# State-space stage of a decoder: four chunks' states side by side on 128 partitions, one scan, and a convolution whose bias ScalarE lays down first

## The diff under test

The state projection's weights are padded from 16 to 32 columns, and chunk g's states go to partitions 32g to 32g+31 of one PSUM bank, by matmuls on different column groups of TensorE. One bias add and one scan over 128 partitions then serve the four chunks, in place of four of each on 16 partitions. The outputs are made by matmuls on four row groups of TensorE, each with 32 input partitions, into the four banks B(g). Each of these two sets of four matmuls signals once, at its end, and starts when all four chunks are there. The constants are laid out four times over the partitions to suit.

In the convolution ScalarE first writes x + conv_b (Identity with a bias) for the pair, between its squares and its logarithms. VectorE then adds the four taps in the order 3, 2, 1, 0 positions back, and the last of them writes x itself; the separate bias add on VectorE is gone. The four semaphores kept_reloaded become one.

```diff
--- before.py
+++ after.py
@@ -56,7 +56,7 @@
 CENTERS = [("center", P), ("mean", P)]
 REST = [("cos", SEQ), ("sin", SEQ), ("head_mask", HEADS // 2), ("ones_of", 48), ("heads_of", G * P),
         ("x0_v", P), ("x0_o", P), ("f_w2", HID),
-        ("s_in", 2 * P), ("s_xp", STATE), ("s_D", P), ("s_out", P), ("s_m1", 2 * P), ("s_m2", 2 * P),
+        ("s_in", 2 * P), ("s_xp", 32), ("s_D", P), ("s_out", P), ("s_m1", 2 * P), ("s_m2", 2 * P),
         ("x1_q", P), ("x1_k", P), ("x1_v", P), ("x1_o", P),
         ("m_gate", 32), ("m_gbias", EXPERTS), ("m_iota", EXPERTS), ("m_sel", 4 * P), ("m_w1", HID), ("m_w2", HID)]
 WCOL, _n = {}, 0
@@ -194,7 +194,7 @@
         spilled, y_kept, prep_loaded = sem("spilled"), sem("y_kept"), sem("prep_loaded")
         x_freed = [sem(f"x_freed{g}") for g in range(G)]
         x_reloaded = [sem(f"x_reloaded{g}") for g in range(G)]
-        kept_reloaded = [sem(f"kept_reloaded{g}") for g in range(G)]
+        kept_reloaded = sem("kept_reloaded")
         x_ready = sem("x_ready")
         centered, squared, var_done, ln_logged, rstd_done = map(
             sem, ["centered", "squared", "var_done", "ln_logged", "rstd_done"])
@@ -250,7 +250,7 @@
 
         sdec = sb("ssm_decay", CHP)
         slog = sb("ssm_decay_log", 1)
-        ln_shifted, conv_step, e_cleared = map(sem, ["ln_shifted", "conv_step", "e_cleared"])
+        ln_shifted, conv_base, conv_step, e_cleared = map(sem, ["ln_shifted", "conv_base", "conv_step", "e_cleared"])
         s_in, silu_done, z_done, s_u, u_ready, s_scanned, s_y, y_gated, s_out, m_up, m_gelu, m_down, m_sum = map(
             sem, ["s_in", "silu_done", "z_done", "s_u", "u_ready", "s_scanned", "s_y", "y_gated", "s_out", "m_up",
                   "m_gelu", "m_down", "m_sum"])
@@ -362,12 +362,12 @@
                 sp.wait_ge(x_ready, ev(last, "conv", g))
                 sp.dma_start(spare_(g), x_(g)).then_inc(x_freed[g], 16)
                 sp.sem_inc(x_reloaded[g], 16)
-                sp.sem_inc(kept_reloaded[g], 16)
+                sp.sem_inc(kept_reloaded, 16)
             for i in range(HALVES):
                 if i < last:
                     for g in range(G):
                         sp.wait_ge(x_ready, ev(i, "mlp", g))
-                        sp.dma_start(xin_(g), keep_dram[:, g * CH:(g + 1) * CH]).then_inc(kept_reloaded[g], 16)
+                        sp.dma_start(xin_(g), keep_dram[:, g * CH:(g + 1) * CH]).then_inc(kept_reloaded, 16)
                     sp.wait_ge(x_ready, ev(i, "attn1", G - 1))
                     for g in range(G):
                         sp.dma_start(spare_(g), res_dram[:, g * CH:(g + 1) * CH]).then_inc(x_reloaded[g], 16)
@@ -1310,13 +1310,17 @@
                     pe.wait_ge(ln_shifted, shifted_at(i, "lns", g))
                     nc.tensor.matmul(to(g), W("s_in")[:, P * step:P * step + P], seqs("hp", g),
                                      start=True, stop=True).then_inc(s_in, 1)
-            for g in range(G):
-                pe.wait_ge(silu_done, one(i, g))
-                nc.tensor.matmul(A(g)[0:STATE, :], W("s_xp"), flat("m0", g), start=True, stop=True).then_inc(s_u, 1)
-            for g in range(G):
-                pe.wait_ge(z_done, one(i, g))
-                pe.wait_ge(s_scanned, one(i, g))
-                nc.tensor.matmul(B(g), W("s_D")[0:STATE, :], seqs("nu", g)[0:STATE], start=True, stop=True).then_inc(s_y, 1)
+            pe.wait_ge(silu_done, one(i, G - 1))
+            for g in range(G):
+                m = nc.tensor.matmul(A(0)[32 * g:32 * g + 32, :], W("s_xp"), flat("m0", g), start=True, stop=True,
+                                     tile_position=(0, 32 * g))
+            m.then_inc(s_u, 1)
+            pe.wait_ge(z_done, one(i, G - 1))
+            pe.wait_ge(s_scanned, i + 1)
+            for g in range(G):
+                m = nc.tensor.matmul(B(g), W("s_D")[32 * g:32 * g + 32, :], seqs("nu", 0)[32 * g:32 * g + 32],
+                                     start=True, stop=True, tile_position=(32 * g, 0))
+            m.then_inc(s_y, 1)
             for g in range(G):
                 pe.wait_ge(y_gated, one(i, g))
                 nc.tensor.matmul(A(g), W("s_out"), flat("m0", g), start=True, stop=True).then_inc(s_out, 1)
@@ -1334,7 +1338,11 @@
                 nc.tensor.matmul(A(g), W("s_m2")[:, P:2 * P], flat("m1", g), start=False, stop=True).then_inc(m_down, 1)
 
         def ssm_scalar(act, i):
-            norm_scalar(act, i, "ln1")
+            for pair in HALF:
+                square_scalar(act, i, "ln1", pair)
+                for g in pair:
+                    nc.scalar.activation(flat("m0", g), x_(g), ACT.Identity, bias=W("conv_b")).then_inc(conv_base, 1)
+                rstd_scalar(act, i, "ln1", pair)
             norm_scalar(act, i, "lns")
             for g in range(G):
                 act.wait_ge(s_in, two(i, 0, g))
@@ -1357,39 +1365,33 @@
             nc.vector.memset(per["E"][:, :].rearrange("p (b t) -> p b t", t=PAD)[:, :, 0:1], 0.0).then_inc(e_cleared, 1)
 
             def conv_at(step, g):
-                return i * (4 * G) + (g // 2 * 8 + step * 2 + g % 2 + 1)
+                return i * (3 * G) + (g // 2 * 6 + step * 2 + g % 2 + 1)
 
             for two in HALF:
                 norm_vector(dve, i, "ln1", W("ln1_w"), two)
                 shift_vector(dve, i, "ln1", two)
-                for back in range(4):
+                for back in (3, 2, 1, 0):
                     for g in two:
-                        if back:
-                            dve.wait_ge(conv_step, conv_at(back - 1, g))
-                            n = SEQ - back
-                            acc = by_seq(flat("m0", g))[:, :, back:SEQ]
-                            nc.vector.scalar_tensor_tensor(acc, seqs("hp", g)[:, :, 0:n], W(f"conv{3 - back}"), acc,
-                                                           ALU.mult, ALU.add).then_inc(conv_step, 1)
+                        n = SEQ - back
+                        acc = by_seq(flat("m0", g))[:, :, back:SEQ]
+                        if back == 3:
+                            dve.wait_ge(ln_shifted, shifted_at(i, "ln1", g))
+                            dve.wait_ge(conv_base, one(i, g))
                         else:
-                            dve.wait_ge(ln_shifted, shifted_at(i, "ln1", g))
-                            nc.vector.scalar_tensor_tensor(by_seq(flat("m0", g)), seqs("hp", g), W("conv3"),
-                                                           by_seq(x_(g)), ALU.mult, ALU.add).then_inc(conv_step, 1)
-                for g in two:
-                    dve.wait_ge(conv_step, conv_at(3, g))
-                    nc.vector.tensor_scalar(x_(g), flat("m0", g), W("conv_b"), None, ALU.add).then_inc(x_ready, 1)
+                            dve.wait_ge(conv_step, conv_at(2 - back, g))
+                        out = acc if back else by_seq(x_(g))
+                        nc.vector.scalar_tensor_tensor(out, seqs("hp", g)[:, :, 0:n], W(f"conv{3 - back}"), acc,
+                                                       ALU.mult, ALU.add).then_inc(conv_step if back else x_ready, 1)
             norm_vector(dve, i, "lns", W("lns_w"))
             shift_vector(dve, i, "lns")
             dve.wait_ge(e_cleared, i + 1)
-            for g in range(G):
-                dve.wait_ge(s_u, one(i, g))
-                nc.vector.tensor_scalar(seqs("E", g)[0:STATE], by_seq(A(g)[0:STATE, :]), W("xp_b")[0:STATE, :], None,
-                                        ALU.add).then_inc(u_ready, 1)
-            for g in range(G):
-                dve.wait_ge(u_ready, one(i, g))
-                nc.vector.tensor_tensor_scan(padded("nu", g)[0:STATE], sdec[0:STATE, :], padded("E", g)[0:STATE], 0.0,
-                                             ALU.mult, ALU.add).then_inc(s_scanned, 1)
-            for g in range(G):
-                dve.wait_ge(s_y, one(i, g))
+            dve.wait_ge(s_u, i + 1)
+            nc.vector.tensor_scalar(seqs("E", 0), by_seq(A(0)), W("xp_b"), None, ALU.add).then_inc(u_ready, 1)
+            dve.wait_ge(u_ready, i + 1)
+            nc.vector.tensor_tensor_scan(padded("nu", 0), sdec[:, :], padded("E", 0), 0.0,
+                                         ALU.mult, ALU.add).then_inc(s_scanned, 1)
+            dve.wait_ge(s_y, i + 1)
+            for g in range(G):
                 nc.vector.tensor_tensor(flat("m0", g), B(g), flat("m1", g), ALU.mult).then_inc(y_gated, 1)
             for g in range(G):
                 dve.wait_ge(s_out, one(i, g))
@@ -1412,7 +1414,7 @@
                 dve.wait_ge(m_down, one(i, g))
                 nc.vector.scalar_tensor_tensor(flat("m2", g), A(g), W("m_b2"), x_(g), ALU.add, ALU.add).then_inc(m_sum, 1)
             for g in range(G):
-                dve.wait_ge(kept_reloaded[g], i * 16 + 16)
+                dve.wait_ge(kept_reloaded, i * (G * 16) + G * 16)
                 dve.wait_ge(m_sum, one(i, g))
                 nc.vector.tensor_tensor(x_(g), flat("m2", g), xin_(g), ALU.add).then_inc(x_ready, 1)
 
```

(8 more changed lines are left out.)

## What the kernel has to compute

```python
def _L1_attn_ref(x, ...):
    xn = _ln(x, ln1_w, ln1_b)
    xc = depthwise_conv(xn, conv_w, taps=4, causal)      # per channel
    x = x + xc + conv_b
    residual = x
    xn = _ln(x, lns_w, lns_b)
    xp, z = split(xn @ in_w + in_b, 2)
    xp, z = silu(xp), sigmoid(z)
    u = xp @ xp_w + xp_b                                 # 128 -> 16
    decay = exp(-exp(A_log))                             # 16
    h = decay * h + u_t                                  # scan over the tokens
    y = (einsum('sbn,nd->sbd', hs, D) * z) @ out_w + out_b
    x = residual + y
    ...                                                  # ln2, MLP
```

## Where the time went without the edit

| | before |
|---|---|
| median of 3 runs | 1918.59 us (1916.66 to 1918.78) |
| the profiled execution: its own time / its span | 1916.64 / 1914.7 us |
| PE busy | 1617.3 us (84%) |
| DVE busy | 1243.3 us (65%) |
| ACT busy | 1139.3 us (60%) |
| POOL busy | 161.5 us (8%) |
| mean granted TensorE clock | 0.931 of full |
| chain that ended last | PE 53%, DVE 20%, issue 13%, ACT 10%, POOL 3% |

### Profiler output for the unedited kernel

One profiled execution on the slowest core, in us unless ns is written; L12 is line 12 of the kernel. 1 busy time (PEld: TensorE's weight loads), 2 busy tenths in 40 slices (PEclk: granted clock), 3 DMA queues, 4 the chain that ended last, 5 costly groups with the idle time before them and its releaser, 6 DMA issues.

```text
span 1914.7 us, 26060 instructions
## 1 busy us (share of the span) xinstructions
PE 1617.3 (84%) x9064; PEld 755.1 (39%) x9064; DVE 1243.3 (65%) x1959; ACT 1139.3 (60%) x1994; POOL 161.5 (8%) x116
## 2 busy tenths in 40 slices
PE   4888887797799997689888779779999779788978
PEld 1333333354445542233333326445554225443543
DVE  6898885585655426699888568555543659534953
ACT  4777765365477764377776536557776346534653
POOL 0000000272000000000000037100000003000300
PEclk8999998999799998799999889889999799999999
DMA  4000000000000003000000000000000000100000
GB/s 155 1 18 1 19 1 0 1 2 2 1 1 1 1 12 113 1 1 18 6 13 1 0 1 2 1 0 1 1 1 21 23 23 2 45 23 1 2 1 23
DMA packets 7761, 25.79 MB, mean 13 GB/s; under 512 B 848, under 2 KB 1104, under 8 KB 6992
## 3 DMA queue, kind: packets, MB, share of 16 engines
q1 hardware_dynamic: 7632, 24.07, 3.5%
HBM read 18.83 MB, written 4.19 MB: 12 GB/s over the span
## 4 chain that ended last, share of the span: by engine, by line
PE 53%; DVE 20%; issue 13%; ACT 10%; POOL 3%; DVEq 0%; DMA 0%; ACTq 0%; POOLq 0%; SPq 0%
PE banks_upper L1084 7%; PE banks_upper L288 6%; PE banks_lower L283 5%; DVE b_m L520 4%; PE banks_upper L939 3%; PE banks_upper L399 2%; DVE b_mx L565 2%; ACT b_rs L298 2%; PE banks_lower L1100 2%; PE banks_upper L740 2%; PE banks_upper L941 2%; PE banks_lower L727 2%; PE banks_lower L1453 2%; ACT b_rs L301 2%; PE banks_lower L399 2%
## 5 line engine op out<-in xcount | busy, mean ns | idle before, releaser
L399 PE MATMUL banks_lower<-b_m,layer_weights 128*128 128x512 f32 x448 | 229.0, 642 | 65.7 <-DVE b_m L520 63.0
L283 PE MATMUL banks_lower<-x,wts 128*128 128x512 f32 x288 | 162.4, 693 | 66.8 <-DVE x L611 26.6
L1161 ACT ACTIVATE b_vs<-banks_upper 128x512 f32<-128x512 f32 x256 | 139.5, 600 | 106.2 <-PE banks_upper L941 105.8
L293 ACT ACTIVATE b_sq<-banks_lower 128x512 f32<-128x512 f32 x144 | 83.3, 595 | 181.1 <-PE banks_lower L283 181.1
L288 PE MATMUL banks_upper<-b_sq,wts 128*128 128x512 f32 x288 | 147.5, 636 | 22.8 <-ACT b_sq L293 22.8
L399 PEld LDWEIGHTS banks_lower<-b_m,layer_weights 128*128 128x128 f32 x448 | 85.6, 199 | 194.2 <-DVE b_m L520 104.5
L1084 PE MATMUL banks_upper<-b_vs,b_m 128*64 128x512 f32 x512 | 138.8, 616 | 0.5
L298 ACT ACTIVATE b_rs<-banks_upper,wts 128x512 f32<-128x512 f32 x144 | 98.9, 687 | 51.1 <-PE banks_upper L288 51.1
L283 PEld LDWEIGHTS banks_lower<-x,wts 128*128 128x128 f32 x288 | 56.7, 213 | 159.0 <-DVE x L611 41.4
L520 DVE SCALAR_TENSOR_TENSOR b_m<-b_sq,layer_weights,b_hp 128x512 f32<-128x512 f32 x160 | 110.1, 747 | 0.0
L837 POOL TENSOR_TENSOR b_m<-b_m,b_sq 128x512 f32<-128x512 f32 x8 | 9.9, 1273 | 1045.2 <-DVE b_sq L872 1045.2
(11 more groups left out here) (291 smaller groups left out, 3475.3 us busy)
## 6 DMA issues: line engine op xcount, KB each, us to landing
layer_weights<-layer_w SPq DMA_DIRECT2D x8, 836.5 KB, 5.5
context<-ctxT SPq DMA_DIRECT2D x4, 1024.0 KB, 8.8
wts<-w SPq DMA_DIRECT2D x1, 2300.0 KB, 13.7
x_in<-xT SPq DMA_DIRECT2D x8, 256.0 KB, 6.1
outT<-x SPq DMA_DIRECT2D x8, 256.0 KB, 2.1
kept<-x_in SPq DMA_DIRECT2D x4, 256.0 KB, 2.4
residual<-x SPq DMA_DIRECT2D x4, 256.0 KB, 2.1
b_kp<-x SPq DMA_DIRECT2D x4, 256.0 KB, 2.3
```

Of the source, the lines that this page charges most:

```text
L283: nc.tensor.matmul(A(g), W("center"), x_(g), start=True, stop=True).then_inc(centered, 1)
L293: nc.scalar.activation(flat("sq", g), A(g), ACT.Square).then_inc(squared, 1)
L399: return nc.tensor.matmul(out, lwt[l % 2][:, LW[name]:LW[name] + P], rhs, start=start, stop=stop)
L1161: nc.scalar.activation(h_(n), banks[4 + n % 3][:, :], ACT.Gelu).then_inc(gelu_done, 1)
```

## Forecast, written ahead of the run

A chain across engines sets the stage's time: VectorE through the convolution, then TensorE and VectorE alternating. Gains of 1.6 and 5.3 us make 6.9 per half, 13.8 in two: 1918.6 - 13.8 = 1904.8, say 1905 us, range 1900 to 1912.

## On the chip

Faster: a run takes 0.81% less time than it did.

The change made the kernel faster: 1901.84 us median of 10 runs (1898.49 to 1913.13) against 1918.64 us of 10 runs before (1916.24 to 1919.78). The ratio is 0.9919, 95% interval 0.9903 to 0.9935. The profiled execution took 1899.22 us.

The account below looks back on a forecast made before the run.

Parts of the forecast that it names:

- the convolution: Convolution stretch: bias pass leaves VectorE, 1.74 us per half; with ScalarE's delay and earlier centring about 1.6 us per half gained.
- the output projection: End of the stage: with all eight passes at the lower clock it lasts 6.8 us instead of 5.77.
- a later stage that the forecast took as fixed: After the stage: the loop's later waits look fixed, so no loss or gain was counted there.
- the overlap of column groups: State projection: matmuls on different 32-column groups overlap, so it takes some 1.1 us instead of 3.61; row groups expected alike.
- The start of the output projection: State to output projection: terms sum to 5.8 us instead of 12.25, so the output projection starts about 6.4 us sooner.
- the states' outputs at the lower clock: States' outputs by four row groups: some 2.0 us at the lower clock, where the eight passes took 6.64.
- its two ways to a slower kernel: Groups running one after another, and ScalarE's new function needing tables swapped ahead of the logarithm: about 1924 us; slower 0.03.
- matmuls one after another: States' part, groups not overlapping: output projection at 766.7, about +0.4 us per half after the convolution's gain.
- Its 1924 us for that case: Whole kernel if groups ran one after another and ScalarE swapped tables ahead of the logarithm: about 1924 us; slower 0.03.
- ScalarE's new passes: Convolution: two passes of about 0.6 us per pair; first pair's logarithm pushed some 0.4 us, second pair's hidden.

## Looking back

### Why the forecast held, and which of its steps did not

The forecast was 1905 us, 13.8 less than before; 1901.8 was measured, 16.8 less. The direction and the sum held. Two of the steps did not: the convolution was to give 3.2 us and gave 0.3, and the output projection was to lose 2.1 us and gained 4.1. Together with 2.5 us lost in a later stage that the forecast took as fixed these errors partly cancelled; that the total came as near as it did is in part luck.

**Main cause: the matmuls of the states overlap in groups.** With four 32-column groups the state projection's eight passes took 1.07 us in place of 3.61, and with four 32-row groups those of the outputs took 1.14 in place of 6.64. With the same layout of the states, one bias add and one scan, but whole-array matmuls on weights padded with zeros, the kernel took 1913.7 us, where the changed kernel took 1903.6 on the same chip: the overlap is worth 10.1 of some 15.8 us. The remaining 5.6 us came with all the rest of the change: one bias add in 0.75 us for four in 3.23, one scan in 1.24 us for four in 4.61 (a scan over 128 partitions costs what one over 16 did, 1.21 us), and a later stretch at another clock. Without the overlap the fewer instructions brought the output projection only 0.3 us forward (12.0 us after the state projection in place of 12.25), since four instructions had run partly behind the matmuls and one has to wait for all of them; 2.1 us per half came from the output projection, 3.70 us at full clock in place of 5.77. The groups with four adds and four scans left as they were have not been run, so how much the two are worth apart is not known. The forecast took the overlap of column groups from attention's matmuls and assumed it for row groups; both are confirmed. The Trainium skill, page "TensorEngine Tiling (Array Packing)", section "Key Properties", says that different tiles of the array can do weight loads and matmuls in parallel. The trace agrees, with 3.4 times the pace of the whole-array form (3.60 over 1.07 us).

**The start of the output projection: right, slightly low.** It was to come 6.4 us sooner per half; it came 7.0 us sooner (5.24 us after the state projection in place of 12.25). Most of the difference is one term: the forecast put the states' outputs at the lower clock (2.0 us); they ran at the upper one (1.14 us). Neither of its two ways to a slower kernel came about: the groups overlapped, and no table load stands between ScalarE's new passes and its logarithms. For matmuls one after another it put the output projection at 766.7 us; its own terms (3.6, 0.8, 1.2, 6.6 and 0.7 us after 753.4) give 766.3, and whole-array matmuls measured 12.0 us after the state projection. Its 1924 us for that case does not follow from the terms that it gives.

**The length of the output projection: wrong sign.** It was to grow from 5.77 to 6.8 us, all passes at the lower clock. It shrank to 3.70 us, as the granted clock stood at 1.00 from 753.9 to 761.8 us where it had been 0.65 over the same work before. That is 4.1 us in both halves on the gaining side, in place of 2.1 on the other, and the main reason that the result lies below the forecast. The failed step was to carry the clock of the old stretch over to the new one. Full clock there is not certain: with the states' part alone, one profiled half of four had all eight passes at the lower clock, in 6.78 us. With three unused matmuls ahead of the last pair's centring in the norm behind the convolution, one half of two had 5.40 us. What decides it was not tried.

**The convolution: wrong.** Moving the bias to ScalarE was to give 1.6 us per half. VectorE's part did become 1.75 us shorter, and ScalarE's new passes cost the first pair only 0.1 us, where 0.4 was forecast. But with this part of the change alone the kernel took 1919.3 us against 1919.35 before (ratio 0.9996, 0.9986 to 1.0005), and with the states' part alone it gained about as much as with both (0.9913 beside 0.9907 in one series; 0.9939 in another, in which the changed kernel was not run). In the traces with the states' part as changed, the whole stage took 44.5 us in four halves of four with the new convolution, and with the old one 44.6 in three of four (46.1 in the fourth, whose output projection ran wholly at the lower clock). The gain was given back in the norm that follows, where TensorE subtracts the mean (the centring) and makes the variance for one pair of chunks and then for the other. Before, the first pair's centring ran at the lower clock, 3.28 us for four passes, hidden behind VectorE's taps, and the last pair's centring and variance at full, 1.98 us each. After, the first ran in 1.98 us, where it helps nobody, and the last two in 2.80 us each, where VectorE waits for them: 1.6 us per half. The forecast counted only VectorE's instructions and left out TensorE's clock behind them. That the lower clock there depends on TensorE's idle time ahead of it is shown by filling it: with three unused matmuls in the gap of 3.5 us the last pair's centring and variance took 1.98 us again in both halves, the stretch from the start of the stage up to the state projection 31.7 in place of 34.7 us, and the kernel 1895.7 us. The swap does not come every time: of the eight profiled halves with the new convolution and no filling, six had it. In the other two, one with the convolution's part alone and one with whole-array matmuls, the lower clock stayed on the hidden centring, and the stretch took 31.7 and 31.6 us.

**Given back later.** In the profiled execution 2.5 us were lost in the second loop, in slower matmuls behind gaps of unchanged length: 1.7 us in the MLP's first projection (5.40 in place of 3.70 us) and 0.9 us up to the end of the attention behind it, whose first scores took 1.98 in place of 1.09 us. The forecast had taken the later stages as fixed. The same 5.40 and 1.98 us stand in the second profile of the changed kernel, and neither with the convolution's part alone (one profile) nor with the states' part alone (two) nor with the gap filled (one), which all have 3.70 and 1.09; with whole-array matmuls in place of the groups the MLP's first projection took 5.40. So the loss seems to belong to the changed kernel and not to chance; what carries it there is not shown. Of the 17.5 us between the two profiled executions, 1.0 us is VectorE's wait at the first loop's jump back, 3.34 us in the one profile of before and 2.3 to 2.5 in all others, that with the convolution's part alone among them; it is not put down to the change.

The Trainium skill, page "TensorE: Matmul & The Clock Gate", section "Part 1: The HAM clock gate", tells of two states of the clock, a default lower one and an upper one that activity releases. The traces agree on the two levels, a granted clock of 0.50 and one of 1.00 (about 0.86 us a pass of 512 float32 columns at the lower and 0.43 at the upper).

### What to carry to other kernels

Where a contraction or an output is only 16 or 32 wide, lay the chunks side by side on the partitions: the elementwise work and the scan cost one pass for all, and the matmuls overlap by groups; the overlap was worth 10.1 of 15.8 us here. Price a stretch of a chain that alternates between engines at both clocks of TensorE, and ask of a saving on VectorE where it puts TensorE's gap: a lower-clock phase that was hidden can come to lie on the critical path and take the saving back. A few filler matmuls in the gap gave 2.95 us per half in the profiled stage here; by the times of the whole kernel (1895.7 us against 1901.8 and 1903.6, in other series) the gain is only likely.

### What the runs showed of the hardware that was not expected

- The length of a gap alone does not tell whether matmuls run at the lower clock. Before, the states' outputs fell to it after a gap of 2.07 us and stayed there for some 10 us; after, the outputs ran at full behind a gap of 2.22 us, and the first centring at full behind 3.78 us. Taken over all profiles, the first centring behind the convolution ran slow in all six halves behind a gap of 4.84 us, and at full in eight of the ten behind 3.78 us. The same kernel does not always do the same: with the convolution's part alone the first centring took 3.78 us in one half and 1.98 in the other, behind the same gap of 3.78 us.
- The time of one kernel scatters by more than most of the steps above are worth: 1898.5 to 1913.1 us in ten runs of the changed kernel and 1898.5 to 1908.4 in five more; before, 1916.2 to 1919.8 in ten, but 1915.9 to 1924.9 in nineteen on another chip. Whether the changed kernel scatters more by itself is therefore not shown.
- VectorE's jump back of the second loop stood 4.79 and 5.22 us in the two profiles of the kernel with the states' part alone, and showed no such stop in the six profiles of the other kernels. What sets it was not tried.
